# DLRM tower: one field looked up in slices on TensorE, three fields of a tile fetched by SyncE

## Chip, cores and metric

One NeuronCore of a Trainium2 chip runs the kernel. The metric is the device time of one execution in microseconds; three runs of the kernel before lie between 597.44 and 597.53 us, with a median of 597.5.

## What is computed

```python
e = jnp.stack([tbl_0[ids[:, 0]], ..., tbl_31[ids[:, 31]]], axis=1)   # 2048 x 32 x 16
z = jnp.sum(e[:, row, :] * e[:, col, :], axis=2)                    # all 496 pairs of fields
h = jnp.concatenate([z, dense_ctx], axis=1)                         # 2048 x 512
h = jnp.maximum(h @ W_top1 + b_top1, 0.0)
h = jnp.maximum(h @ W_top2 + b_top2, 0.0)
y = h @ W_top3
```

For each of 2048 samples one row of 16 fp32 values is looked up in each of 32 tables. Seventeen tables have 1000 or 1250 rows, six have 12,500, nine have 125,000. The dot products of all pairs and 16 dense values go through three dense layers (512, 256, 1).

## The kernel before, in words

The samples are 16 tiles of 128. The rows of a tile come in two ways.

**By TensorE, the 17 small fields.** A table is split into 125 groups of 10 (or 8) rows. The ids divided by 10 (by 8) are compared with the partition number, which gives a one-hot matrix of groups by samples (`distances` and `onehots` on ScalarE, from `gids`, which SyncE broadcasts for each tile). `look_up` (L624 to L640) then multiplies it with the table, which is kept as three bf16 parts (L638), so that each sample has all rows of its group in PSUM; a matmul before them (L635) adds a large negative number to all but the row that the id names. `pick` on VectorE (L458 to L466) takes the maximum over the rows. The fields come in six rounds, `ROUNDS`, of 3, 3, 2, 2 (tens), 4 and 3 (eights) fields; rounds alternate between two PSUM banks, so a round waits for the pick of the one two before.

**By GpSimd, the 15 large fields.** One indirect DMA (L363) fetches the rows of a field for a tile: 240 gathers, in the order of tiles and of three groups of 7, 5 and 3 fields. They run ahead of the other engines and depend on none.

**Work on a tile.** VectorE multiplies pairs into `prod` in seven steps (`small_products`, L473; `group_with_before`, L482; `circle`, L491; `last_group_inside`, L501) and sums the last 112 pairs itself (`sum_pairs`, L510). The first 384 pairs are summed and transposed by TensorE, three chunks of 128 pairs, each by 16 accumulating transposes (`sum_chunk`, L656); `turn` (L663) transposes the chunk that VectorE summed. `layer1` (L676, four pieces of 128 outputs), `layer2` (L685) and `layer3` (L692) follow one and two tiles later. ScalarE copies between PSUM and SBUF and applies the relus.

**Order.** Each engine runs its own `window(t)`, written by hand, with semaphores between them; windows 2 to 13 are a loop of two (`place` 0: even tile, `place` 1: odd). TensorE's window is chunk 2 and the turn of tile t-1, layer 2 of t-2, layer 1 piece 0 of t-1, layer 3 of t-2, rounds 2 and 3 of t+1, chunk 0 of t, layer 1 piece 1, rounds 4 and 5, chunk 1, piece 2, round 0 of t+2, piece 3, round 1. VectorE's is small_products(t), picks 0 and 1 of t+1, group 0, picks 2 and 3, circle 0, group 1, picks 4 and 5, circle 1, first sums, group 2, last sums. ScalarE's `copy_small(t+1)` (L861) copies the small fields to PSUM for the next small_products, and comes at the end of its window, after all pieces of relu1 and copy_y. SyncE loads gids and the dense values of a tile.

## Time and profile before

| what | value |
|---|---|
| median of three runs | 597.5 us |
| the profiled execution | 596.98 us |
| its span, first to last instruction | 595.1 us |
| TensorE busy in the span | 285.8 us (48%), 2748 matmuls |
| VectorE busy | 250.1 us (42%) |
| ScalarE busy | 146.1 us (25%) |
| GpSimd busy | 236.9 us (40%) |

The span is the time between the first and the last instruction of the profiled execution; 1.9 us of its device time lie around it. Busy shares are means over two very different halves: GpSimd works only in the first 312 us, TensorE almost wholly after 339 us.

### The profile page before, as it was taken

To read this page: it belongs to the slowest core of one execution; us is meant where nothing else is said; L and a number is where in the kernel's file an instruction comes from. 1 tells how busy PE (TensorE), PEld (TensorE's weight loads), DVE (VectorE), ACT (ScalarE), POOL (GpSimd) and SP (SyncE) were. 2 spreads that over 40 slices of the span, in tenths; PEclk is the share of its full clock that TensorE was granted. 3 is DMA by queue.
4 is the path that set the end of the run, shared out by engine and by line. 5 is a ranking of instruction groups with operands and counts; after the bars stand their busy time and mean duration, and the time that the engine had idled before them with its cause. 6 is when DMAs were issued, how large, how long until landed. Compare 5 with 4: busy or idle time off the path is not lost.

```text
span 595.1 us, 7424 instructions
## 1 busy us (share of the span) xinstructions
PE 285.8 (48%) x2748; PEld 264.3 (44%) x2748; DVE 250.1 (42%) x326; ACT 146.1 (25%) x311; POOL 236.9 (40%) x250
## 2 busy tenths in 40 slices
PE   3310100100000001000310399999999999999998
PEld 1200000000000001000300299999999999999987
DVE  6100100000000022000100299988888889988973
ACT  5200100000000021000000155555445544555222
POOL 6777777777777777777770000000000000000000
PEclk9555555555555555555555599999999999999999
DMA  6600100000000000000000011111100111110000
GB/s 154 193 7 7 44 7 7 7 7 6 6 7 8 7 7 6 6 6 6 6 6 1 0 41 39 39 40 38 38 28 12 36 38 38 38 38 1 2 2 1
DMA packets 19036, 14.51 MB, mean 24 GB/s; under 512 B 9727, under 2 KB 16461, under 8 KB 19022
## 3 DMA queue, kind: packets, MB, share of 16 engines
q1 hardware_dynamic: 10284, 11.69, 6.1%
q0 software_dynamic: 7680, 1.98, 3.4%
q10 hardware_dynamic: 1058, 0.66, 0.4%
q8 instruction: 8, 0.13, 0.1%
q14 instruction: 6, 0.05, 0.0%
HBM read 14.24 MB, written 0.08 MB: 24 GB/s over the span
## 4 chain that ended last, share of the span: by engine, by line
PE 44%; another core or an unknown queue 38%; issue 12%; DVE 3%; ACT 1%; SPq 1%; DMA 0%; ACTq 0%; DVEq 0%
PE bank L656 15%; PE bank L676 9%; PE bank L638 9%; PE bank L685 5%; PE bank L635 3%; PE bank L692 1%; DVE emb L463 1%; PE bank L773 1%; PE bank L621 1%; DVE mask L431 1%; DMA tab<-tbl 0%; DVE parts L449 0%; ACT bank L818 0%; DVE prod L473 0%
## 5 line engine op out<-in xcount | busy, mean ns | idle before, releaser
L363 POOL DMA_INDIRECT emb<-tbl,idx x240 | 235.7, 982 | 74.4 <-issue 73.4
L463 DVE TENSOR_REDUCE emb<-bank 128x480 f32 (+5 forms) x96 | 55.1, 588 | 314.1 <-remote 269.1
L638 PE MATMUL bank<-parts,onehot 125*128 125x160 bf16 (+1 forms) x816 | 88.5, 237 | 80.6 <-issue 80.6
L635 PE MATMUL bank<-far_ten,named_ten 100*128 100x160 bf16 x160 | 39.4, 246 | 162.0 <-issue 102.1
L638 PEld LDWEIGHTS bank<-parts,onehot 125*128 125x128 bf16 x816 | 66.9, 102 | 91.0 <-issue 90.5
L656 PE MATMUL bank<-ident,prod 128*128 128x128 f32 x768 | 98.7, 283 | 0.0
L482 DVE TENSOR_TENSOR prod<-emb,bank 128x1904 f32<-128x1904 f32 (+5 forms) x51 | 94.1, 1849 | 0.0
L656 PEld LDWEIGHTS bank<-ident,prod 128*128 128x128 f32 x768 | 92.5, 196 | 0.0
L635 PEld LDWEIGHTS bank<-far_ten,named_ten 100*128 (+1 forms) x160 | 16.2, 102 | 166.2 <-issue 133.6
L676 PE MATMUL bank<-zT,w_sb 128*128 128x128 f32 x480 | 63.6, 276 | 1.4 <-ACT zT L875 1.4
L676 PEld LDWEIGHTS bank<-zT,w_sb 128*128 128x128 f32 x480 | 58.2, 192 | 1.8 <-ACT zT L875 1.8
L853 ACT COPY emb<-emb (+1 forms) x16 | 4.8, 298 | 174.7 <-issue 153.6
L635 PE MATMUL bank<-far_eight,named_eight 70*128 70x128 bf16 x112 | 25.5, 228 | 37.3 <-issue 37.3
L473 DVE TENSOR_TENSOR prod<-bank,emb 128x2176 f32<-128x2176 f32 x16 | 38.8, 2424 | 8.8 <-ACT bank L861 8.0
L881 ACT ACTIVATE h1T<-bank,b_sb 128x128 f32<-128x128 f32 x60 | 22.0, 367 | 73.2 <-PE bank L676 73.2
L847 ACT ACTIVATE onehot<-distance,one 125x1152 bf16<-125x1152 bf16 (+1 forms) x30 | 35.8, 1196 | 0.0
L510 DVE TENSOR_REDUCE z_last<-prod 128x22 f32<-128x352 f32 (+3 forms) x32 | 34.8, 1087 | 2.2
L837 ACT ACTIVATE distance<-gids,minus_row 125x1152 bf16<-125x1152 f16 (+1 forms) x30 | 34.4, 1194 | 0.1
L685 PE MATMUL bank<-h1T,w_sb 128*128 128x128 f32 x240 | 29.2, 275 | 0.0
L685 PEld LDWEIGHTS bank<-h1T,w_sb 128*128 128x128 f32 x240 | 28.0, 192 | 0.0
L635 PEld LDWEIGHTS bank<-far_eight,named_eight 70*128 (+1 forms) x112 | 11.1, 99 | 37.8 <-issue 37.8
L868 ACT COPY bank<-emb 128x112 f32 (+3 forms) x32 | 7.8, 242 | 67.1 <-issue 63.0
(71 smaller groups left out, 141.3 us busy)
## 6 DMA issues: line engine op xcount, KB each, us to landing
gids<-small_ids_f SPq DMA_DIRECT2D x16, 544.0 KB
emb<-tbl,idx POOLq DMA_INDIRECT x240
w_sb<-w SPq DMA_DIRECT2D x1, 1024.0 KB
w_sb<-w SPq DMA_DIRECT2D x1, 512.0 KB
tab<-tbl SPq DMA_DIRECT2D x7, 56.0 KB
tab<-tbl SPq DMA_DIRECT2D x5, 70.0 KB
tab<-tbl ACTq DMA_DIRECT2D x5, 70.0 KB
z_last<-dense SPq DMA_DIRECT2D x16, 8.0 KB
```

Of the source, the lines that this page charges most:

```text
L363: nc.gpsimd.indirect_dma_start(emb[:, t, at:at + D], None, tables[f], bass.IndirectOffsetOnAxis(ap=idx[:, t, f:f + 1], axis=0)).then_inc(d ...
L463: nc.vector.tensor_reduce(emb_at(t, SMALL_PLACE + first, n).rearrange("p a x -> p (a x)"), bank[:, from_bank, 0:width_of(r)].rearrange("p ...
L473: nc.vector.tensor_tensor(prod[:, 0:PAIR_AT[1] * D].rearrange("p (k x) -> p k x", k=SHIFTS), strided(bank[:, E_BANK, 0:S * D], [[0, SHIFTS ...
L482: return nc.vector.tensor_tensor(prod[:, at * D:(at + n * a) * D].rearrange("p (j i d) -> p j i d", j=n, d=D), strided(emb_at(t, PLACES[g] ...
L510: nc.vector.tensor_reduce(z_last[:, place, first - SUM_AT:end - SUM_AT], prod[:, first * D:end * D].rearrange("p (a d) -> p a d", d=D), AX ...
L635: nc.tensor.matmul(look, named[0:rows, bass.ts(t, P)], far[0:rows, field * w:(field + 1) * w], start=True, stop=False)
L638: mm = nc.tensor.matmul(look, onehot[:, place, i, :], parts[:, k, CAND_AT[i] * D:CAND_AT[i + 1] * D], start=False, stop=(k == PARTS - 1))
L656: mm = nc.tensor.matmul(bank[:, Z_BANK + place, c * P:(c + 1) * P], v[:, d, :], ident[:], start=(d == 0), stop=(d == D - 1), is_transpose= ...
L676: mm = nc.tensor.matmul(bank[:, H1_BANK + n % 2, 0:P], w1_sb[:, c, n * P:(n + 1) * P], zT[:, place, c, :], start=(c == 0), stop=(c == CHUN ...
L685: mm = nc.tensor.matmul(bank[:, H2_BANK, m * P:(m + 1) * P], w2_sb[:, c, m * P:(m + 1) * P], h1T[:, c, :], start=(c == 0), stop=(c == H1 / ...
L837: nc.scalar.activation(distance[:, first * P:(first + n) * P].rearrange("p (f j n) -> p f j n", f=n, n=SUB), gids[0:ROWS, place, :].rearra ...
L847: nc.scalar.activation(onehot[:, place, first:first + n, :].rearrange("p f b -> p (f b)"), distance[:, first * P:(first + n) * P], ACT.Rel ...
```

## The change

Field 26 has 12,500 rows. For tiles 3, 5, ... 15 it is looked up on TensorE: its table is ten slices of 1250 rows, each with a one-hot matrix of its own, and 1 + 10 x 3 matmuls of 160 columns accumulate into one place of round 3's bank. `pick_sliced` takes its maximum. SyncE loads the table over the fp32 copy of the small ones (`tab`), TensorE and ScalarE split it into three bf16 parts in four rounds (three of 480 columns, one of 160) in windows 0 and 1, and ScalarE makes the one-hots in odd windows (`apart`, `onehot_slices`, 1280 columns each) from `sids`, which SyncE broadcasts.

SyncE fetches fields 29, 30 and 31 of tile 14: 128 samples x 3 rows of 64 bytes, each by a DMA of its own whose source row comes from a register; one load puts the ids of four samples into registers. Twenty samples are fetched before the windows, then 12, 12, 12 and nine times 8. GpSimd skips these ten gathers: 230 are left.

For odd tiles up to 13, VectorE sums chunk 2 (its first `sum_pairs` has 150 sums instead of 22) and TensorE turns it with one transpose. `pick` reads PSUM as row by row and no longer with an element's candidates side by side. gids are loaded one window before their use, not two. The order in the windows of TensorE and ScalarE is new.

```diff
+SLICED = 26
+LOOKED = [f for f in range(F) if VOCABS[f] == 1250] + [f for f in range(F) if VOCABS[f] == 1000]
+FETCHED = [29, 30, 31]
+FETCHED_TILE = TILES - 2
+LARGE = [SLICED] + [f for f in range(F) if f not in LOOKED + [SLICED] + FETCHED]
...
+TEN_FIELDS = LOOKED[0:TENS] + [SLICED]
...
+SLICES = VOCABS[SLICED] // (ROWS * SLOTS)
+SLICED_ROUND, SLICED_COL = 3, 320
+FIRST_SLICED = 3
+SLICE_ROUNDS = [(0, 3), (3, 3), (6, 3), (9, 1)]
...
-TURN_SUMS = 3
+TURN_SUMS = 2
...
+FETCHES = [20, 12, 12, 12] + [8] * 9 + [0]
+AT_ONCE = 4
@@ -315,15 +375,50 @@
+            sp.wait_ge(tab_copied, 2 * len(ROUNDS))
+            rows_of_slices = tables[SLICED].rearrange("(s p c) d -> p s (c d)", p=ROWS, c=SLOTS)
+            table = tab[:, 0:SLICES * SLOTS * D].rearrange("p (s x) -> p s x", s=SLICES)
+            sp.dma_start(table[0:EVEN, :, :], rows_of_slices[0:EVEN, :, :]).then_inc(table_loaded, 16)
+            sp.dma_start(table[EVEN:ROWS, :, :], rows_of_slices[EVEN:ROWS, :, :]).then_inc(table_loaded, 16)
...
+            def fetch(k):
+                first = sum(FETCHES[:k])
+                for at0 in range(first, first + FETCHES[k], AT_ONCE):
+                    _, rows = nc.values_load_multi_w_load_instructions(
+                        fetched_ids[:, at0:at0 + AT_ONCE, :], engines=[mybir.EngineType.SP],
+                        min_val=0, max_val=VOCABS[FETCHED[0]] - 1,
+                        skip_runtime_bounds_check_because="an id is a row number of its table")
+                    for k_, row_of in enumerate(rows):
+                        b, i = at0 + k_ // len(FETCHED), k_ % len(FETCHED)
+                        at = (PLACES[1] + i) * D
+                        sp.dma_start(emb[b:b + 1, FETCHED_TILE, at:at + D],
+                                     tables[FETCHED[i]][bass.ds(row_of, 1), :]).then_inc(fetched[i], 16)
+            sp.wait_ge(slices_stored, 16)
+            load_sids(FIRST_SLICED)
+            sp.wait_ge(fetched_ids_loaded, 16)
+            sp.wait_ge(distance_made, stretches_done(1, len(STRETCHES) - 1))
+            load_gids(3)
+            fetch(0)
             for t in range(2, TILES):
-                if t + 1 < TILES:
-                    sp.wait_ge(distance_made, stretches_done(t - 1, len(STRETCHES) - 1))
-                    load_gids(t + 1)
                 sp.wait_ge(summed, chunks_done(t - 2, CHUNKS - 1))
                 load_dense(t)
+                if t + 2 < TILES:
+                    sp.wait_ge(distance_made, stretches_done(t, len(STRETCHES) - 1))
+                    load_gids(t + 2)
+                if t % 2 == 0 and FIRST_SLICED < t + 1 < TILES:
+                    sp.wait_ge(slices_apart, sliced_before(t + 1))
+                    load_sids(t + 1)
+                if t <= FETCHED_TILE:
+                    fetch(t - 1)
@@ -351,9 +446,14 @@
+                        if t == FETCHED_TILE and f in FETCHED:
+                            continue
+                        if f == SLICED and t >= FIRST_SLICED and t % 2 == FIRST_SLICED % 2:
+                            continue
@@ -461,9 +567,16 @@
                 nc.vector.tensor_reduce(
-                    emb_at(t, SMALL_PLACE + first, n).rearrange("p a x -> p (a x)"),
-                    bank[:, from_bank, 0:width_of(r)].rearrange("p (x c) -> p x c", c=CANDS[first]),
+                    emb_at(t, SMALL_PLACE + first, n).rearrange("p a (f d) -> p (a f) d", d=D),
+                    bank[:, from_bank, 0:width_of(r)].rearrange("p (f c d) -> p f d c", c=CANDS[first], d=D),
                     AX.X, ALU.max).then_inc(picked, 1)
...
@@ -511,27 +624,37 @@
...
                     pick(t + 1, 2)
+                    if apart:
+                        dve.wait_ge(looked, rounds_done(t + 1, SLICED_ROUND))
+                        pick_sliced(t + 1)
                     pick(t + 1, 3)
...
-                    dve.wait_ge(summed, chunks_done(t - 1, TURN_SUMS - 1))
+                    if place == 1:
+                        dve.wait_ge(summed, chunks_done(t - 1, TURN_SUMS))
...
+                    for field in fetched:
+                        dve.wait_ge(field, 16 * P)
...
-                sum_pairs(t, place, SUM_AT, PAIR_AT[5])
@@ -638,15 +761,55 @@
+                if apart and r == SLICED_ROUND:
+                    look = bank[:, to_bank, SLICED_COL:SLICED_COL + SLOTS * D]
+                    at = TEN_FIELDS.index(SLICED) * SLOTS * D
+                    nc.tensor.matmul(look, named_ten[0:ten_rows, bass.ts(t, P)],
+                                     far_ten[0:ten_rows, at:at + SLOTS * D], start=True, stop=False)
+                    for k in range(SLICES):
+                        for i in range(PARTS):
+                            mm = nc.tensor.matmul(look, sliced[:, k, :], slice_parts[:, i, k, :],
+                                                  start=False, stop=(k == SLICES - 1 and i == PARTS - 1))
...
+                nc.tensor.matmul(left, ident[0:ROWS, 0:ROWS], tab[:, slice_cols_of(r)], start=True, stop=False)
+                pe.wait_ge(slice_firsts, r + 1)
+                nc.tensor.matmul(left, minus_ident_bf[0:ROWS, 0:ROWS],
+                                 slice_parts[:, 0, first:first + n, :].rearrange("p s x -> p (s x)"),
+                                 start=False, stop=True).then_inc(slice_rests, 1)
...
+                pe.wait_ge(slice_seconds, r + 1)
+                nc.tensor.matmul(left, ident[0:ROWS, 0:ROWS], tab[:, slice_cols_of(r)], start=True, stop=False)
+                for i in range(PARTS - 1):
+                    mm = nc.tensor.matmul(left, minus_ident_bf[0:ROWS, 0:ROWS],
+                                          slice_parts[:, i, first:first + n, :].rearrange("p s x -> p (s x)"),
+                                          start=False, stop=(i == PARTS - 2))
+                mm.then_inc(slice_rests, 1)
...
+                    if apart is not None and r == SLICED_ROUND:
+                        pe.wait_ge(slices_made, apart + 1)
+                    look_up(t, place, r, apart=apart is not None)
@@ -665,6 +828,8 @@
                 pe.wait_ge(z_summed, sums_done(t, SUMS - 1))
+                if place == 1:
+                    turn(place, 2)
@@ -693,22 +858,36 @@
+                if before == 0:
+                    first_rest_of_slices(0)
+                    second_rest_of_slices(0)
+                if place == 1:
+                    sum_chunk(t - 1, 1 - place, 2, GROUP1_STEP)
+                elif before > 1:
+                    layer2(t - 2)
+                if before == 1:
+                    second_rest_of_slices(2)
                 if before > 0:
-                    sum_chunk(t - 1, 1 - place, 2, GROUP1_STEP)
                     turn_sums(t - 1, 1 - place, loads)
+                if before == 1:
+                    first_rest_of_slices(3)
+                if look:
+                    look_up_rounds(t + 1, 1 - place, (2, 3), apart)
                 if before > 1:
-                    layer2(t - 2)
-                if before > 0:
-                    layer1(t - 1, 1 - place, 0)
-                if before > 1:
-                    layer3(t - 2)
-                if look:
-                    look_up_rounds(t + 1, 1 - place, (2, 3))
+                    if place == 1:
+                        layer2(t - 2)
+                    else:
+                        layer3(t - 2)
+                if before == 1:
+                    second_rest_of_slices(3)
                 sum_chunk(t, place, 0, SMALL_STEP)
                 if before > 0:
-                    layer1(t - 1, 1 - place, 1)
+                    if before > 1 and place == 1:
+                        layer3(t - 2)
+                    layer1(t - 1, 1 - place, 0)
...
@@ -716,20 +895,26 @@
                 if before == 0:
-                    pe.wait_ge(named_made, 3)
+                    pe.wait_ge(named_made, 4)
                     turn_masks(2)
+                    first_rest_of_slices(1)
                 sum_chunk(t, place, 1, CIRCLE0_STEP)
                 if before > 0:
-                    layer1(t - 1, 1 - place, 2)
+                    layer1(t - 1, 1 - place, 1)
                 else:
+                    second_rest_of_slices(1)
                     pe.wait_ge(named_made, 6)
                     turn_masks(3)
                 if ahead:
                     look_up_rounds(t + 2, place, (0,))
                 if before > 0:
-                    layer1(t - 1, 1 - place, 3)
+                    layer1(t - 1, 1 - place, 2)
                 if ahead:
                     look_up_rounds(t + 2, place, (1,))
+                if before > 0:
+                    layer1(t - 1, 1 - place, 3)
+                if before == 0:
+                    first_rest_of_slices(2)
@@ -848,6 +1032,41 @@
...
+            def apart(t, k):
+                act.wait_ge(sids_loaded, 16 * (k + 1))
+                act.wait_ge(looked, rounds_done(t - 2, SLICED_ROUND))
+                nc.scalar.activation(
+                    sliced[:].rearrange("p s (j n) -> p s j n", n=SUB),
+                    sids[0:ROWS, :].rearrange("p (j s n) -> p s j n", s=SLICES, n=SUB),
+                    ACT.Abs, bias=minus_row[0:ROWS, :]).then_inc(slices_apart, 1)
+            def onehot_slices(k):
+                act.wait_ge(slices_apart, k + 1)
+                at = sliced[:].rearrange("p s b -> p (s b)")
+                nc.scalar.activation(at, at, ACT.Relu, bias=one[0:ROWS, :], scale=-1.0).then_inc(slices_made, 1)
@@ -891,41 +1110,65 @@
                 if ahead:
                     distances(t + 2, place, 0, loads)
-                    distances(t + 2, place, 1, loads)
-                if before > 0:
-                    copy_z(t - 1, 1 - place)
-                if before > 1:
+                if before == 1:
+                    slice_second_of(2)
+                    slice_third_of(2)
+                if before > 1 and place == 0:
                     relu2(t - 2, 0)
                     relu2(t - 2, 1)
                 if before > 0:
-                    relu1(t - 1, 0)
+                    copy_z(t - 1, 1 - place)
+                if ahead:
+                    distances(t + 2, place, 1, loads)
+                if before == 0:
+                    for r in range(len(SLICE_ROUNDS)):
+                        slice_first_of(r)
+                    slice_second_of(0)
                 if ahead:
                     onehots(t + 2, place, 0)
+                if before == 0:
+                    slice_third_of(0)
+                if before == 1:
+                    slice_second_of(3)
                 copy_group(t, 0, GROUP0_STEP)
-                if before == 0:
+                if before == 1:
+                    slice_third_of(3)
+                if before > 1 and place == 1:
+                    relu2(t - 2, 0)
+                    relu2(t - 2, 1)
+                if slices is not None:
+                    apart(t + 2, slices)
+                if before > 0:
+                    relu1(t - 1, 0)
+                else:
                     copy_named(1)
                 if ahead:
                     onehots(t + 2, place, 1)
-                if before > 0:
-                    relu1(t - 1, 1)
-                else:
+                if before == 0:
                     copy_named(2)
+                    slice_second_of(1)
                 copy_group(t, 1, GROUP1_STEP)
+                if slices is not None:
+                    onehot_slices(slices)
                 if before == 0:
+                    slice_third_of(1)
                     copy_named(3)
                 if look:
                     wrap(t + 1)
                 if before > 0:
-                    relu1(t - 1, 2)
-                    relu1(t - 1, 3)
+                    relu1(t - 1, 1)
                 if before > 1:
                     copy_y(t - 2)
+                if before > 0:
+                    relu1(t - 1, 2)
                 if look:
                     copy_small(t + 1)
+                if before > 0:
+                    relu1(t - 1, 3)
```

**TensorE at the start of an even window**, before. L656 is a chunk, L663 the turn, L685 layer 2, L676 a piece of layer 1, L692 layer 3, L635 and L638 the look-up (here round 2). Rows of registers and their waits are left out in all four pieces.

```order
L656 MATMUL bank<-ident,prod 128x128 [waits made]
L656 MATMUL bank<-ident,prod 128x128 x15
L663 MATMUL bank<-ident,z_last 128x128 [waits dense_loaded1]
L685 MATMUL bank<-h1T,w_sb 128x128 [waits h1_done]
L685 MATMUL bank<-h1T,w_sb 128x128 x7
L676 MATMUL bank<-zT,w_sb 128x128 [waits h1_done]
L676 MATMUL bank<-zT,w_sb 128x128 x3
L692 MATMUL bank<-h2T,w_sb 1x128 [waits h2_done]
L635 MATMUL bank<-far_ten,named_ten 128x160
L638 MATMUL bank<-parts,onehot 128x160 x3
```

And of the change (L850 layer 2, L826 turns, L758 and L761 look-up, L767 and L771 the sliced one, L857 layer 3, L819 a chunk, L841 layer 1):

```order
L850 MATMUL bank<-h1T,w_sb 128x128 [waits h1_done]
L850 MATMUL bank<-h1T,w_sb 128x128 x7
L826 MATMUL bank<-ident,z_last 128x128 [waits z_summed]
L826 MATMUL bank<-ident,z_last 128x128 [waits dense_loaded1]
L758 MATMUL bank<-far_ten,named_ten 128x160
L761 MATMUL bank<-parts,onehot 128x160 x3
...
L767 MATMUL bank<-far_ten,named_ten 128x160
L771 MATMUL bank<-slice_parts,sliced 128x160 x30
L857 MATMUL bank<-h2T,w_sb 1x128 [waits h2_done]
L819 MATMUL bank<-ident,prod 128x128 x15
L841 MATMUL bank<-zT,w_sb 128x128 [waits h1_done]
L841 MATMUL bank<-zT,w_sb 128x128 x3
```

Chunk 2 has gone from even windows, rounds 2 and 3 stand behind layer 2 and the two turns, and layer 1 behind chunk 0.

**ScalarE at the end of an even window**, before: wrap, two pieces of relu1, copy_y, copy_small; the last row is the next window's first distance.

```order
L853 COPY emb<-emb 128x128
L881 ACTIVATE h1T<-bank,b_sb 128x128 [waits h1_ready] x2
L892 COPY y<-bank 1x128
L861 COPY bank<-emb 128x272
L837 ACTIVATE distance<-gids,minus_row 125x1152 [waits onehot_made,gids_loaded1]
```

And of the change:

```order
L1072 COPY emb<-emb 128x128
L1100 ACTIVATE h1T<-bank,b_sb 128x128 [waits h1_ready]
L1111 COPY y<-bank 1x128
L1100 ACTIVATE h1T<-bank,b_sb 128x128 [waits h1_ready]
L1080 COPY bank<-emb 128x272
L1100 ACTIVATE h1T<-bank,b_sb 128x128 [waits h1_ready]
L1021 ACTIVATE distance<-gids,minus_row 125x1152 [waits onehot_made,gids_loaded1]
```

copy_small (L1080) stands directly behind the third piece of relu1 (L1100), the fourth piece behind it.

## Rows read from the trace of the kernel before

**Rows 1.** By stretch: us; PE, PEld, DVE, ACT, POOL busy (count); clock; DMA; GB/s.

```profile
450.00:500.00 50.00, 50.00 (x534) 48.69 (x534) 44.38 (x49) 25.99 (x57) 0.00 (x0) 1.00 0.10 34
550.00:595.00 45.00, 41.40 (x382) 38.93 (x381) 30.63 (x37) 11.93 (x41) 0.00 (x0) 1.00 0.01 1
```

**Rows 2.** The chain in order of time: chunk 2 of tiles 1 and 2.

```profile
361.17 1.84 PE bank L656 x16
...
377.26 1.85 PE bank L656 x16
```

**Rows 3.** Costliest groups: the gathers; then GpSimd in order of time, the last two.

```profile
L363 POOL DMA_INDIRECT emb<-tbl,idx x240 | 235.7, 982 | 74.4 <-issue 73.4
...
309.61 1.10 POOL L363 DMA_INDIRECT emb<-tbl,idx  x1 [0.30 <-issue]
311.02 1.10 POOL L363 DMA_INDIRECT emb<-tbl,idx  x1 [0.30 <-issue]
```

**Rows 4.** TensorE in order of time, among the gathers and after.

```profile
79.63 0.26 PE L638 MATMUL bank<-parts,onehot 125*128 125x128 bf16 x1 [2.54 <-issue]
...
82.43 0.26 PE L638 MATMUL bank<-parts,onehot 125*128 125x128 bf16 x1 [2.54 <-issue]
...
339.71 0.53 PE L638 MATMUL bank<-parts,onehot 125*128 125x128 bf16 x3
```

**Rows 5.** TensorE in order of time, one window (turn, layers, rounds, chunks).

```profile
459.41 0.27 PE L663 MATMUL bank<-ident,z_last 128*128 128x128 f32 x1
...
461.31 1.06 PE L676 MATMUL bank<-zT,w_sb 128*128 128x128 f32 x8
...
462.29 0.60 PE L692 MATMUL bank<-h2T,w_sb 128*1 128x128 f32 x4
...
462.82 0.24 PE L635 MATMUL bank<-far_ten,named_ten 100*128 100x160 bf16 x1
...
463.95 2.01 PE L656 MATMUL bank<-ident,prod 128*128 128x128 f32 x16
...
465.80 1.06 PE L676 MATMUL bank<-zT,w_sb 128*128 128x128 f32 x8
...
466.69 0.22 PE L635 MATMUL bank<-far_eight,named_eight 70*128 70x128 bf16 x1
...
468.29 2.02 PE L656 MATMUL bank<-ident,prod 128*128 128x128 f32 x16
...
472.81 0.23 PE L635 MATMUL bank<-far_ten,named_ten 100*128 100x160 bf16 x1
```

**Rows 6.** ScalarE in order of time: strided copy, then plain cast, of 512 columns.

```profile
14.88 1.03 ACT L818 COPY bank<-tab 125x512 f32<-125x512 f32 x1
15.94 0.59 ACT L822 CAST parts<-bank 125x512 bf16<-125x512 f32 x1
```

**Rows 7.** VectorE in order of time, the same window.

```profile
467.91 1.24 DVE L463 TENSOR_REDUCE emb<-bank 128x512 f32 x2 [0.68 <-PE bank L638]
...
469.52 0.52 DVE L510 TENSOR_REDUCE z_last<-prod 128x22 f32<-128x352 f32 x1
...
471.78 1.65 DVE L510 TENSOR_REDUCE z_last<-prod 128x90 f32<-128x1440 f32 x1
474.12 2.42 DVE L473 TENSOR_TENSOR prod<-bank,emb 128x2176 f32<-128x2176 f32 x1 [0.69 <-ACT bank L861]
476.46 1.21 DVE L463 TENSOR_REDUCE emb<-bank 128x480 f32 x2
```

**Rows 8.** ScalarE in order of time: relu1 of the last piece.

```profile
473.01 0.37 ACT L881 ACTIVATE h1T<-bank,b_sb 128x128 f32<-128x128 f32 x1 [1.41 <-PE bank L676]
```

**Rows 9.** Groups by shape, 350 to 550 us: picks of 480 columns (busy us, mean ns).

```profile
L463 DVE TENSOR_REDUCE emb<-bank 128x480 f32 x24 | 14.6, 648 | 0.0
```

**Rows 10.** SyncE in order of time: a load among the gathers, one in a window.

```profile
25.00 0.70 SPq L315 DMA_DIRECT2D w_sb<-w  x1
...
475.81 0.33 SPq L298 DMA_DIRECT2D z_last<-dense  x1
```

185 lines of the change are left out of this document (131 added, 54 removed).

## Prediction

> **What bounds the kernel now.** I read the busy time by stretch first, then the gathers, then one steady window engine by engine. In the second half TensorE is busy for all of 50 us in 50 at full clock, VectorE for 44.4 of them [rows 1]: the steady windows are TensorE's, one every 16.1 us [rows 2]. In the first half neither works much. GpSimd issues 240 gathers, busy 235.7 us plus 74.4 us of gaps, 1.29 us each on average; the last ones start 1.40 us apart, at 309.6 and 311.0 [rows 3]. While they run, two matmuls of TensorE with nothing to wait for start 2.80 us apart, and three of them fit into 0.53 us from 339.7 on [rows 4]. What holds the instructions back I can't see. But 240 x 1.40 us from the first gather at 3 us ends at 339, where the slow pace ends: I read the first part as 1.40 us per gather, and the rest as windows. So the sum has three terms: gathers removed, work added between the release and the steady state, and what a pair of windows costs.
>
> **Gathers removed.** Ten: seven of field 26, three of tile 14. At 1.40 us each, the pace that explains 339, 14.0 us; at the average of 1.29 us [rows 3], 12.9. I take 14.0. Should the crowding at the end of POOL vanish, it could be a few us more; at least nothing in the rows makes it less than 12.9.
>
> **The table split of field 26.** A wide round is two fp32 products of 480 columns and three bf16 ones. Eight instructions, four products of 128 columns, advance TensorE by 0.89 us (465.80 to 466.69), 1.74 ns a column, so 0.83 us for 480; sixteen bf16 ones of 160 columns take 1.13 us (462.82 to 463.95), 0.071 us each, so 0.21 us for 480 [rows 5]. A round costs 2.3 us, the narrow last one 0.8. The first round's seven instructions (an fp32 product counts twice) run among the gathers, where each displaces another at 2.8 us [rows 4]; and the earlier release takes five more away (14.0 / 2.8). These twelve come after the release at about 0.11 us: 1.3 us. The other rounds are 2.3 + 2.3 + 0.8 = 5.4 us behind the release, and one round trip to ScalarE, whose cast of 512 columns takes 0.59 us [rows 6], has no cover in window 1: 0.7 us. Sum: 7.4 us, with 4 if they fit into waits that windows 0 and 1 have now, 10 if they run at half clock. Its other parts (the constants for one more field, the second store of ids, the table load) lie under the gathers, which hide them as long as TensorE is behind its instructions and not behind data.
>
> **A pair of windows, TensorE's work.** A sliced look-up is 31 matmuls at 0.071 us, 2.2 us. Odd tiles lose one chunk of sixteen transposes, 1.85 us (463.95 to 465.80), and get one turn, 0.1 us (459.41 to the start of layer 2) [rows 5]. Net +0.47 us a pair, 3.3 us over the seven. If TensorE stayed busy, this would be all.
>
> **A pair of windows, VectorE's chain.** VectorE sums chunk 2 of odd tiles instead: 128 sums more in its first reduction. The reductions of 22 and of 90 sums take 0.52 and 1.65 us [rows 7], 16.6 ns a sum, so +2.13 us. On average it has the time: 5.6 us idle in 50 [rows 1] are 3.6 us a pair. But the new order makes it a link in a circle. The chain from an even window through the odd one back to it, each piece from a row:
>
> - Third piece of layer 1 to small_products: PE starts its next work at 472.81, ScalarE's relu1 is at 473.01, and VectorE starts the products at 474.12 [rows 5, 7, 8], 1.3 us. In the new order copy_small directly follows this relu1, so 1.2 us.
> - small_products and pick 0: 2.34 us to the start of the pick (474.12 to 476.46) [rows 7], 0.65 us for it [rows 9], together 3.0.
> - TensorE then: rounds 2 and 3 1.13, layer 2 1.8, chunk 0 1.85, layer 3 0.53, layer 1 0.89, round 4 (four of seven fields in 1.60) 0.91: 7.1 us [rows 5].
> - Pick 4 (0.3 us after its round) to the end of the last sum, 467.91 to 473.43, 5.52 us [rows 7], plus the 2.13: 7.95 us.
> - small_products and pick 0 of the even window: 3.0 us. VectorE comes to them late, since it has just finished.
> - TensorE: rounds 2 and 3 with the slices 3.34, layer 3 0.53, chunk 0 1.85, layer 1 0.89, rounds 4 and 5 1.60, chunk 1 1.85, layer 1 0.89, round 0 0.85, layer 1 0.89: 12.7 us.
>
> The sum is 1.2 + 3.0 + 7.1 + 7.95 + 3.0 + 12.7 = 34.95 us a pair against 2 x 16.1 = 32.2 now. Before, the rounds 2 and 3 come 5.3 us into a window (from 1.85 us ahead of 459.41 to 462.82) and the pick they need is long there; now they come after 2.6 us in an even window and 2.0 in an odd one, and what was behind them (layer 1, piece 0) has gone to after chunk 0. In an even window TensorE also meets layer 2 first, right after the relu of the last layer 1 piece that it needs; this 0.6 us lies beside the longer wait for the pick. So +2.75 us a pair, and seven pairs (windows 1 and 2 up to 13 and 14) make 19.3 us. Both ends: 0.47 us a pair if the circle never closes, 3.8 if each wait in the loops adds 0.2 us. The clock does not add to it: with TensorE at 41.4 of 45 us the granted clock is still 1.00 [rows 1].
>
> **ScalarE and SyncE.** ScalarE's two passes over 1280 columns every second window, about 2.7 us, fit: it is busy 26 of 50 us [rows 1]; I cost them at nothing, and where that cover is gone relu1 and with it small_products come later. SyncE fetches 24 rows of 64 B in a window (36 in three). Its loads now take 0.33 us each in a window, 0.70 among the gathers [rows 10]. 24 x 0.38 (with the step between) is 9 us of 17, and the ids load waits for it less than a window, so nothing; the first 60 fetches lie under the gathers. I have no row of a fetch by a register; 0.65 us each would fill the windows (rival 3).
>
> **Sum.** 597.0 (the profiled execution: a span of 595.1 and 1.9 around it) - 14.0 + 7.4 + 19.3 = 609.7. The median of the runs is 0.5 us above the profiled execution: 610.2 us.
>
> **A layout that may cost more.** pick now reads PSUM 64 B apart, it read neighbours before. ScalarE's copy of 512 columns from SBUF 64 B apart takes 1.03 us, the cast of 512 neighbours 0.59 [rows 6]; TensorE reads chunks 64 B apart at 0.116 us for 128 columns, neighbours at 0.111 [rows 5], no penalty to speak of. I take none for VectorE, which needs an element every 1.04 ns, slower than TensorE's 0.9. The Trainium skill speaks against this in "Advanced Engine Details and Errata", section Memory Cachelines: PSUM has lines of two fp32 values, and a new line with each access costs; and it speaks for it in "VectorE: DVE Perf Modes", Mode 1x: the plain mode makes no assumption on strides. No row here shows a strided pick. Rival 2 is what the first would give.
>
> **Rivals.**
> 1. *The circle stays open, TensorE stays the bound*: 597.0 - 14.0 + 7.4 + 3.3 + 0.5 = 594.2 us, faster. For it: VectorE's idle time, and a TensorE busy all the time now. Against it: the chain above, each link of which is in the code. It decides as soon as a pair's chain is under 32.7 us, if for instance small_products starts 2.3 us earlier than I have it. 26%.
> 2. *Strided picks at two cycles an element*: 2496 elements a window (ten fields of 160, seven of 128) at 1.04 ns more are 2.6 us. VectorE's own work is 14.7 us a window (16.1 less the 1.4 it waits), so 2 x (14.7 + 2.6) + 2.13 + 0.4 + 0.5 of waits = 37.6 us a pair: 7 x 5.4 = 37.8 instead of 19.3, 628.7 us. 12%.
> 3. *SyncE is late with its own loads*: at two slots of 0.70 us a fetch, 324 fetches behind the release take 454 us against 210 of windows; 650 us or more. It decides from 0.65 us. 5%.
> 4. *Gains and losses cancel* within 0.2% (what a measurement of this kernel can tell from no change), 597.5 +- 1.2: a circle of 33.3 us a pair. 2%.
>
> My own case, 603 to 618 by the ends of its terms, has 55%. Slower by over 0.2% is 55 + 12 + 5 = 72%. The range leaves rivals 2 and 3 out and takes in rival 1: 592 to 620.
>
> **What the profile would show.** The last gather start near 297, and matmuls at full pace from 325: else the first term is wrong. In the windows: even ones of about 18.5 us with a wait of TensorE for the pick before rounds 2 and 3 of over 1 us, odd ones of 16.5; VectorE's longer reduction at 2.65 us, and no wait of it before small_products of even tiles. TensorE busy at 100% there makes rival 1 right; picks of 480 over 1 us make rival 2 right; TensorE or ScalarE waiting for ids or dense loads, rival 3. A release that moves by other than 13 to 14 us would mean that gathers are not what times it.

## The result, and the profile after

The changed kernel takes 614.63 us (median of 8 runs, 614.1 to 615.52), the kernel before 597.53 (8 runs, 597.12 to 598.2): a ratio of 1.0287, 95% interval 1.0276 to 1.0298. It is slower by 17.1 us; the forecast was 610.2. The profiled execution has a span of 613.5 us against 595.1, and I follow these 18.4 us through the trace.

**The gathers.** GpSimd's group of gathers among the costliest, to be held against [rows 3]:

```profile
L463 POOL DMA_INDIRECT emb<-tbl,idx x230 | 225.5, 980 | 71.9 <-issue 70.9 <-DMA idx<-ids 1.0
```

The last of the 230, on GpSimd in order of time:

```profile
298.42 0.94 POOL L463 DMA_INDIRECT emb<-tbl,idx  x1 [0.30 <-issue]
```

It starts at 298.42, where 297 was foretold. TensorE's first matmul after it:

```profile
299.04 1.96 PE L797 MATMUL bank<-tab,ident 125*125 125x480 f32 x2 [68.43 <-issue]
```

From there 34 matmuls start within 6.8 us, and then the slow pace comes back until the release. So the 2.80 us between matmuls of [rows 4] are not TensorE's pace through the whole first part: it stands still for long (68.43 us here; 91.44 us before 221.73 in the kernel before) and runs bursts between.

**The marks.** TensorE of the changed kernel in order of time: the last slow matmul among the gathers and the first two that come together, then chunk 0 (L819, 16 transposes) of windows 2, 4 and 14, with two waits between:

```profile
325.05 0.26 PE L744 MATMUL bank<-ident_bf,mask 128*70 128x128 bf16 x1 [1.14 <-issue]
325.76 0.41 PE L744 MATMUL bank<-ident_bf,mask 128*70 128x128 bf16 x2 [0.45 <-issue]
...
363.70 2.07 PE L819 MATMUL bank<-ident,prod 128*128 128x128 f32 x16
...
393.42 2.05 PE L850 MATMUL bank<-h1T,w_sb 128*128 128x128 f32 x16 [1.91 <-ACT h1T L1100]
...
397.47 0.24 PE L758 MATMUL bank<-far_ten,named_ten 110*128 110x160 bf16 x1 [1.78 <-DVE emb L569]
...
401.38 2.07 PE L819 MATMUL bank<-ident,prod 128*128 128x128 f32 x16
...
577.89 2.07 PE L819 MATMUL bank<-ident,prod 128*128 128x128 f32 x16
```

The same marks in the kernel before (L656 is its chunk):

```profile
339.42 0.39 PE L638 MATMUL bank<-parts,onehot 125*128 125x128 bf16 x2 [0.41 <-issue]
...
367.39 2.01 PE L656 MATMUL bank<-ident,prod 128*128 128x128 f32 x16
...
399.58 2.01 PE L656 MATMUL bank<-ident,prod 128*128 128x128 f32 x16
...
560.51 2.01 PE L656 MATMUL bank<-ident,prod 128*128 128x128 f32 x16
```

The release, by which I mean the start from which matmuls follow each other at full pace, comes 13.7 us earlier, at 325.76 against 339.42 (foretold: 14.0). From all these starts follows the ledger of the span:

| stretch | before, us | after, us | difference |
|---|---|---|---|
| start to the release | 339.42 | 325.76 | -13.7 |
| release to chunk 0 of window 2 | 27.97 | 37.94 | +10.0 |
| window 2 to 4, the first pair | 32.19 | 37.68 | +5.5 |
| window 4 to 14, five pairs | 160.93 | 176.51 | +15.6 |
| window 14 to the end | 34.59 | 35.61 | +1.0 |

The gain is there and is more than given back. Busy time in a steady stretch, with the columns of [rows 1]:

```profile
450.00:500.00 50.00, 47.66 (x506) 45.46 (x504) 43.74 (x47) 28.86 (x57) 0.00 (x0) 1.00 0.17 47
```

TensorE, before busy all the time, idles 2.3 us in 50, at a granted clock that stays 1.00. One pair, in TensorE's order of time (L758 begins a look-up, L850 is layer 2, L771 the slices, L819 a chunk):

```profile
449.84 0.24 PE L758 MATMUL bank<-far_ten,named_ten 110*128 110x160 bf16 x1 [0.37 <-DVE emb L569]
...
464.74 2.05 PE L850 MATMUL bank<-h1T,w_sb 128*128 128x128 f32 x16 [0.46 <-ACT h1T L1100]
...
468.11 0.24 PE L758 MATMUL bank<-far_ten,named_ten 110*128 110x160 bf16 x1 [1.10 <-DVE emb L569]
...
469.32 2.24 PE L771 MATMUL bank<-slice_parts,sliced 125*128 125x160 bf16 x30
...
472.02 2.07 PE L819 MATMUL bank<-ident,prod 128*128 128x128 f32 x16
```

VectorE's in the same stretch (L586 small_products, L569 picks, L623 sums):

```profile
446.80 2.42 DVE L586 TENSOR_TENSOR prod<-bank,emb 128x2176 f32<-128x2176 f32 x1 [0.56 <-ACT bank L1080]
449.14 1.21 DVE L569 TENSOR_REDUCE emb<-bank 128x480 f32 x2
...
457.44 1.24 DVE L569 TENSOR_REDUCE emb<-bank 128x512 f32 x2 [1.60 <-PE bank L761]
...
459.03 2.65 DVE L623 TENSOR_REDUCE z_last<-prod 128x150 f32<-128x2400 f32 x1
...
464.99 2.42 DVE L586 TENSOR_TENSOR prod<-bank,emb 128x2176 f32<-128x2176 f32 x1
467.32 1.21 DVE L569 TENSOR_REDUCE emb<-bank 128x480 f32 x2
```

TensorE waits for the pick at 449.84 (0.37 us) and at 468.11 (1.10 us), as foretold; the long reduction takes 2.65 us; small_products of the even tile, at 464.99, waits for nothing, since VectorE comes straight from its sums, while that of the odd tile waits for copy_small. The six legs of the circle, predicted and measured: 1.2 and 1.18, 3.0 and 3.04 (446.80 to 449.84), 7.1 and 7.29, 7.95 and 7.86, 3.0 and 3.12 (464.99 to 468.11), 12.7 and 12.83. They add up to 35.32 us, the distance of the same instruction in neighbouring pairs. That alone proves nothing, since each leg is measured to where the next begins; what can be tested is that the two waits for a pick stand where the circle has them, and what the experiments below take out of single legs.

**SyncE.** Its DMAs in order of time (L356 dense, L352 slice ids, L401 fetches; the look-up ids go out between, right behind each dense load):

```profile
341.49 0.37 SPq L356 DMA_DIRECT2D z_last<-dense  x1
...
343.48 17.20 SPq L401 DMA_DIRECT2D emb<-tbl  x36
360.73 0.37 SPq L356 DMA_DIRECT2D z_last<-dense  x1
...
362.73 16.85 SPq L401 DMA_DIRECT2D emb<-tbl  x36
379.63 0.37 SPq L356 DMA_DIRECT2D z_last<-dense  x1
...
380.51 0.43 SPq L352 DMA_DIRECT2D sids<-small_ids_f  x1
```

ScalarE's first pass over the slice ids, in windows 3 and 7:

```profile
384.88 1.36 ACT L1060 ACTIVATE sliced<-sids,minus_row 125x1280 bf16<-125x1280 f16 x1 [4.25 <-DMA sids<-small_ids_f]
...
454.80 1.36 ACT L1060 ACTIVATE sliced<-sids,minus_row 125x1280 bf16<-125x1280 f16 x1 [1.17 <-DMA sids<-small_ids_f]
```

This I had not foreseen. A turn is what SyncE does from one dense load to the next. Three turns of 36 fetches take 19.2, 18.9 and 19.6 us, and windows are shorter; the slice ids are issued at 380.51, and ScalarE starts on them at 384.88, after a wait of 4.25 us. Behind it, in the first pair, relu1 is late for layer 2 (1.91 us at 393.42) and the pick for the rounds (1.78 us at 397.47).

### The profile page after: what moved, and what is told of

Read it like the earlier page. It is cut to its first block, busy times and chain, and to the rows that moved or that the text cites. A ratio compares the mean times of both kernels' runs of the same rounds, so it can differ in the third digit from the quotient of the medians.

```text
span 613.5 us, 8949 instructions
## 1 busy us (share of the span) xinstructions
PE 299.1 (49%) x2888; PEld 269.7 (44%) x2888; DVE 266.6 (43%) x335; ACT 167.1 (27%) x337; POOL 226.7 (37%) x240
## 4 chain that ended last, share of the span: by engine, by line
another core or an unknown queue 40%; PE 25%; issue 16%; DVE 8%; SPq 6%; DMA 2%; ACT 2%; DVEq 1%; ACTq 0%
PE bank L819 7%; PE bank L761 5%; PE bank L841 4%; SPq L401 4%; DVE prod L586 2%; PE bank L771 2%; DVE emb L569 2%; DVE prod L595 2%; PE bank L758 2%; PE bank L850 2%; DMA sids<-small_ids_f 1%; PE bank L857 1%; SPq L394 1%; PE bank L960 1%
## 5 line engine op out<-in xcount | busy, mean ns | idle before, releaser
L463 POOL DMA_INDIRECT emb<-tbl,idx x230 | 225.5, 980 | 71.9 <-issue 70.9
L569 DVE TENSOR_REDUCE emb<-bank 128x480 f32 (+5 forms) x96 | 54.3, 586 | 310.9 <-remote 247.1
L761 PE MATMUL bank<-parts,onehot 125*128 125x160 bf16 (+1 forms) x816 | 85.8, 235 | 69.8 <-issue 69.8
L761 PEld LDWEIGHTS bank<-parts,onehot 125*128 125x128 bf16 x816 | 66.1, 101 | 75.5 <-issue 75.1
L758 PE MATMUL bank<-far_ten,named_ten 110*128 110x160 bf16 x160 | 38.8, 242 | 111.0 <-issue 100.7
L819 PE MATMUL bank<-ident,prod 128*128 128x128 f32 x656 | 82.7, 279 | 5.0 <-issue 5.0
L819 PEld LDWEIGHTS bank<-ident,prod 128*128 128x128 f32 x656 | 77.7, 195 | 5.5 <-issue 5.5
L758 PEld LDWEIGHTS bank<-far_ten,named_ten 110*128 (+1 forms) x160 | 16.1, 100 | 117.2 <-issue 112.2
L841 PE MATMUL bank<-zT,w_sb 128*128 128x128 f32 x480 | 64.5, 279 | 0.7 <-ACT zT L1094 0.7
L841 PEld LDWEIGHTS bank<-zT,w_sb 128*128 128x128 f32 x480 | 58.0, 192 | 2.2 <-issue 1.3
L623 DVE TENSOR_REDUCE z_last<-prod 128x90 f32<-128x1440 f32 (+4 forms) x32 | 49.7, 1553 | 2.2
L1100 ACT ACTIVATE h1T<-bank,b_sb 128x128 f32<-128x128 f32 x60 | 22.0, 366 | 80.6 <-PE bank L841 80.4
L586 DVE TENSOR_TENSOR prod<-bank,emb 128x2176 f32<-128x2176 f32 x16 | 38.7, 2420 | 4.0 <-ACT bank L1080 3.4
L758 PE MATMUL bank<-far_eight,named_eight 70*128 70x128 bf16 x112 | 25.7, 229 | 28.0 <-issue 27.9
L797 PE MATMUL bank<-tab,ident 125*125 125x480 f32 (+1 forms) x8 | 4.4, 642 | 69.6 <-issue 68.4
L1021 ACT ACTIVATE distance<-gids,minus_row 125x1152 bf16<-125x1152 f16 (+1 forms) x30 | 35.9, 1204 | 0.4
L850 PE MATMUL bank<-h1T,w_sb 128*128 128x128 f32 x240 | 30.2, 279 | 4.7 <-ACT h1T L1100 4.7
L797 PEld LDWEIGHTS bank<-tab,ident 125*125 125x125 f32 x8 | 1.4, 218 | 70.4 <-issue 69.1
L850 PEld LDWEIGHTS bank<-h1T,w_sb 128*128 128x128 f32 x240 | 27.9, 192 | 6.0 <-ACT h1T L1100 5.3
```

Of the source, the lines that this page charges most:

```text
L463: nc.gpsimd.indirect_dma_start(emb[:, t, at:at + D], None, tables[f], bass.IndirectOffsetOnAxis(ap=idx[:, t, f:f + 1], axis=0)).then_inc(d ...
L569: nc.vector.tensor_reduce(emb_at(t, SMALL_PLACE + first, n).rearrange("p a (f d) -> p (a f) d", d=D), bank[:, from_bank, 0:width_of(r)].re ...
L586: nc.vector.tensor_tensor(prod[:, 0:PAIR_AT[1] * D].rearrange("p (k x) -> p k x", k=SHIFTS), strided(bank[:, E_BANK, 0:S * D], [[0, SHIFTS ...
L623: nc.vector.tensor_reduce(z_last[:, place, first - SUM_AT:end - SUM_AT], prod[:, first * D:end * D].rearrange("p (a d) -> p a d", d=D), AX ...
L758: nc.tensor.matmul(look, named[0:rows, bass.ts(t, P)], far[0:rows, field * w:(field + 1) * w], start=True, stop=False)
L761: mm = nc.tensor.matmul(look, onehot[:, place, i, :], parts[:, k, CAND_AT[i] * D:CAND_AT[i + 1] * D], start=False, stop=(k == PARTS - 1))
```

## The experiments

Each run's time stands beside that of the kernel before on the same chip (597.3 to 597.7). To read "pair": the distance of the same instruction two windows on. The edits are to the changed kernel; the two kernels with the fetches alone start from the kernel before.

**Fetches alone.** The kernel before, with the three fetched fields; the load of look-up ids stays where it was in the loop, and the fetches go behind each turn:

```diff
 for t in range(2, TILES):
     if t + 1 < TILES:
         sp.wait_ge(distance_made, stretches_done(t - 1, len(STRETCHES) - 1))
         load_gids(t + 1)
+    if t == 2:
+        fetch(0)
     sp.wait_ge(summed, chunks_done(t - 2, CHUNKS - 1))
     load_dense(t)
+    if t <= FETCHED_TILE:
+        fetch(t - 1)
```

> The kernel before with nothing but the fetches of fields 29 to 31 of tile 14 by SyncE (237 gathers). If a gather is worth 1.40 us of release, and SyncE's fetches cost the windows nothing because its loads are issued two windows ahead here: 597.5 - 4.2 = 593.3 us, matmuls at full pace from about 335. If the number of gathers does not time the release: 597.5. If 36 fetches in a window make SyncE's own loads late, the first three windows are longer by 1 to 3 us each: 595 to 600.

Measured: 622.35 us, ratio 1.0419 (1.0402 to 1.0437). All three expectations missed, by 22 us and more. SyncE in order of time (L307 dense, L344 fetches, L303 look-up ids):

```profile
345.43 0.37 SPq L307 DMA_DIRECT2D z_last<-dense  x1
346.95 17.18 SPq L344 DMA_DIRECT2D emb<-tbl  x36
364.17 0.37 SPq L303 DMA_DIRECT2D gids<-small_ids_f  x1
```
ScalarE's first use of the ids (L876) in order of time:

```profile
368.05 2.29 ACT L876 ACTIVATE distance<-gids,minus_row 125x1152 bf16<-125x1152 f16 x2 [10.13 <-DMA gids<-small_ids_f]
```

In the kernel before, ids go out 0.4 us behind the dense load, at 348.91. Here 36 fetches of 17.18 us stand between: they go out at 364.17, and the window that needs them waits 10.13 us; another such wait, at 410.21, is 8.22 us. The change is different in just this: its ids go out ahead of the fetches. (The kernel before and the change both issue the ids of tile t+2 right behind the dense load of tile t, 0.4 us after it, at 348.91 and 341.91. So their ids go out equally early, and "one window before their use, not two", as I described the change, is wrong.) So rival 3 of the prediction was real, in a form I had not thought of: a fetch takes 0.41 us (and the four-sample id read some 1.2 us more per twelve), far under my 0.65, and the time is still 25 us above the kernel before, 29 above the same fetches in the next experiment, when a load with a due time is queued behind them.

Not all of it is waiting. In two stretches TensorE's granted clock falls to its lower level, 0.50 (1.2 of 2.4 GHz), here the first:

```profile
365.00:375.50 10.50, 4.56 (x27) 3.74 (x28) 0.23 (x1) 5.74 (x10) 0.00 (x0) 0.52 0.17 54
```

From the end of each wait to the next chunk 0 it is 4.64 and 4.07 us, where the kernel before has 2.64 (461.31 to 463.95): an estimated 3.4 of the 29 us are the clock's.

**Fetches alone, in the order of the change.** The same, with ids ahead of the fetches:

```diff
+sp.wait_ge(distance_made, stretches_done(1, len(STRETCHES) - 1))
+load_gids(3)
+fetch(0)
 for t in range(2, TILES):
-    ...
-    load_gids(t + 1)
     sp.wait_ge(summed, chunks_done(t - 2, CHUNKS - 1))
     load_dense(t)
+    if t + 2 < TILES:
+        sp.wait_ge(distance_made, stretches_done(t, len(STRETCHES) - 1))
+        load_gids(t + 2)
     if t <= FETCHED_TILE:
         fetch(t - 1)
```

> The kernel before plus the three fetched fields alone (237 gathers), as in the first experiment, but with SyncE's work in the order of the change: each turn loads dense, then the ids for the look-up of two windows on, and only then fetches its rows. Theory (the 25 us of the first experiment came from look-up ids queued behind fetches, and not from the fetches as such): 597.4 less 3 x 1.40 = 593.2 us, at most 595 if the three turns of 36 fetches delay the dense and id loads a little; last gather starts near 308. Rival (fetches on SyncE cost by themselves, in any order): 600 us or more.

Measured: 593.35 us against 597.33, ratio 0.9932 (0.9918 to 0.9946): **faster than both kernels.** TensorE in order of time at the release:

```profile
335.23 0.39 PE L677 MATMUL bank<-parts,onehot 125*128 125x128 bf16 x2 [0.41 <-issue]
```

Busy time in a steady stretch, columns as in [rows 1]:

```profile
445.40:478.90 33.50, 33.50 (x353) 32.64 (x352) 30.13 (x35) 17.49 (x37) 0.00 (x0) 1.00 0.11 35
```

The release moved from 339.42 to 335.23, 4.2 us or 3 x 1.40, and TensorE is busy all of the time. SyncE's long turns are there as well (dense loads at 345.42, 364.67, 383.56, 402.70), and hardly anybody waits for them: the one wait for ids is 0.51 us, at 406.83. The ids of a turn now go out before its fetches and not behind them.

**No fetches in the change.**

```diff
-sp.wait_ge(fetched_ids_loaded, 16)
-fetch(0)
-        if t <= FETCHED_TILE:
-            fetch(t - 1)
-if t == FETCHED_TILE and f in FETCHED:
-    continue
```

> The changed kernel without the fetches, 233 gathers. The release goes 4.2 us later. The sliced ids (sids) then reach ScalarE without its wait of 4.25 us in the first pair of windows and of 1.2 to 1.3 us in the later ones. If the steady pair of 35.3 us is the circle through VectorE alone, it stays 35.0 to 35.3 and only the first pair falls from 37.7 to that: 614.6 + 4.2 - 2.4 = 616.4 us. If SyncE is what makes the pairs long, they fall to 32.7 and the time to about 600.

Measured: 615.38 us, ratio 1.0297 (1.0281 to 1.0312), with a pair of 35.32 us as before (layer 2, sixteen matmuls, at 380.89, 416.21 and 451.52 on its chain), the first pair too (chunk 0 at 366.44 and 401.76). So the pair has nothing to do with fetches, and the three gathers that they save give 0.75 us of 4.2.

**Picks 0 and 1 ahead of small_products,** so that TensorE's rounds 2 and 3 no longer wait behind 2.34 us of products:

```diff
 def window(t, place, ...):
+    if look and before > 0:
+        pick(t + 1, 0)
+        pick(t + 1, 1)
     small_products(t, before > 0)
-    if look:
+    if look and before == 0:
```

> The changed kernel with picks 0 and 1 of the next tile ahead of small_products on VectorE, in all windows but the first. The work is the same. Circle: rounds 2 and 3 no longer wait for small_products, the pair goes from 35.3 to about 33.3 us (TensorE's 32.7 and the 0.6 of layer 2 behind its relu), 614.6 - 7 x 2.0 = 601 us. VectorE's load as the bound: no change, 614 to 616, since it has the same instructions.

Measured: 604.55 us, ratio 1.0114 (1.0099 to 1.013); the pair is 33.50 us (chunk at 433.43, 466.93, 500.43). No work was taken away, and 10 us went: it is the circle, not VectorE's load.

**The turn undone:** chunk 2 of odd tiles is again transposed in the window after, and VectorE sums 90 columns there in place of 150.

```diff
-if place == 1:
-    dve.wait_ge(summed, chunks_done(t - 1, TURN_SUMS))
+dve.wait_ge(summed, chunks_done(t - 1, TURN_SUMS))
 ...
-sum_pairs(t, place, SUM_AT + (1 - place) * P, PAIR_AT[5])
+sum_pairs(t, place, SUM_AT + P, PAIR_AT[5])
 ...
-if place == 1:
-    turn(place, 2)
 ...
-if place == 1:
+if before > 0:
     sum_chunk(t - 1, 1 - place, 2, GROUP1_STEP)
-elif before > 1:
+if place == 0 and before > 1:
     layer2(t - 2)
```

> The changed kernel with chunk 2 of odd tiles back on TensorE: VectorE loses 2.13 us a pair, TensorE gains 1.74. Circle with the early rounds as its cause: the odd tile's sums end in time, but TensorE's own 34.4 us and its wait for pick 0 in odd windows make 34.9 us a pair, 0.4 less than now: 612 us. VectorE's load as the cause: 35.3 - 2.1 = 33.2 us a pair, 600 us.

Measured: 611.33 us, ratio 1.0231 (1.0216 to 1.0247), pair 35.01 us (chunks at 454.19 and 489.21), VectorE busy 41.5 us in 450 to 500 in place of 43.7. VectorE lost 2.2 us of work in 50, and a pair got shorter by only 0.3: what it saved in the circle TensorE took up with its 16 transposes.

**One slice in place of ten:**

```diff
-for k in range(SLICES):
+for k in range(1):
     for i in range(PARTS):
         mm = nc.tensor.matmul(look, sliced[:, k, :], slice_parts[:, i, k, :],
-                              start=False, stop=(k == SLICES - 1 and i == PARTS - 1))
+                              start=False, stop=(i == PARTS - 1))
```

> The changed kernel, in which the look-up of field 26 runs over one slice in place of ten (4 matmuls of 80 columns in place of 31; the rest, the table's split, the ids, the pick, is all there; what it looks up in the other nine slices is left out). Theory (circle: the slice matmuls lie on it, 27 x 0.11 = 3.0 us a pair): pair 35.32 - 2.9 = 32.4 us, and 614.6 - 6.5 x 2.9 = 595 to 596 us. Rival (VectorE's load or the SyncE ids set the pair): 612 us or more.

Measured: 602.46 us, ratio 1.0087 (1.0073 to 1.01). My expectation took 0.11 us for a slice matmul without a row. In the change, thirty take 2.17 us to the start of what follows (469.32 to 471.49), here three take 0.31 (465.23 to 465.54): 1.86 us for 27, 0.069 each. 35.32 - 1.86 = 33.46, and the pair is 33.44:

```profile
445.76 0.24 PE L758 MATMUL bank<-far_ten,named_ten 110*128 110x160 bf16 x1 [0.37 <-DVE emb L569]
...
464.03 0.24 PE L758 MATMUL bank<-far_ten,named_ten 110*128 110x160 bf16 x1 [1.10 <-DVE emb L569]
...
479.20 0.24 PE L758 MATMUL bank<-far_ten,named_ten 110*128 110x160 bf16 x1 [0.37 <-DVE emb L569]
```

The same instruction at 445.76 and 479.20, with the waits of 0.37 and 1.10 us that it has in the change: the same circle, shorter by one leg. The first pair gained nothing (37.79 us): the granted clock is at 0.50 there from 393.3 to 396.6, right after a wait of 1.91 us for relu1.

**Picks first and one slice** (both edits above):

> Picks 0 and 1 ahead of small_products, and the look-up of field 26 over one slice in place of ten (what it looks up in the other nine is left out). Theory (with picks first the circle is open and TensorE's and VectorE's own work sets the pair: VectorE 30.8 us, TensorE 31.5 us): pair 31.5 to 32.3 us, 604.55 - 6.5 x 1.5 = 594 to 597 us. Rival (33.4 us, which both the one-slice run and the picks-first run show, is a bound of something else, such as SyncE or ScalarE): pair 33.4 us and 602 us or more.

Measured: 594.85 us, ratio 0.9956 (0.9943 to 0.997); the pair is 31.63 us (dense loads at 442.81 and 474.44). By stretch:

```profile
445.00:478.00 33.00, 32.54 (x342) 31.45 (x341) 32.19 (x35) 20.22 (x40) 0.00 (x0) 1.00 0.18 59
```

33.4 us was no bound of anything: with the circle open VectorE is busy 32.19 us of 33 and TensorE 32.54; now their own work counts. Even so this kernel, with most of the slices left out, is 1.5 us slower than the fetches alone. That is not the slices' doing: its first two pairs are 37.27 and 33.10 us, 7.1 us more than two of 31.63, with a wait of 7.29 us for the slice ids behind SyncE's long turns and the clock at 0.50 from 387.6 to 391.0.

**Where the fetches stand, with picks first.** Three runs. The first spreads the three turns of 36 fetches over every other turn, the second has none (the edit of "no fetches" on top of "picks first"), the third spreads them over the other parity:

```diff
-FETCHES = [20, 12, 12, 12] + [8] * 9 + [0]
+FETCHES = [20, 8, 12, 8, 12, 8, 12] + [8] * 6 + [0]
```

> The kernel with picks 0 and 1 ahead of small_products (604.55 us, pair 33.50 us), with the three turns of 36 fetches no longer in a row but every other one, ahead of none of the slice-id loads. Theory (three turns of 19.2 us in SyncE's queue against windows of some 17 us put the slice ids 4.3 us late once, near 385 us, and that is lost): 601 to 603 us, the wait on sids near 385 us down from 4.3 us to under 2. Rival (the lateness is covered by the circle and costs nothing): 604.5 us as before.

> Picks 0 and 1 ahead of small_products, and no fetches (233 gathers). Theory: the release comes 3 x 1.40 = 4.2 us later, the late slice ids of the first pair (some 3 to 4 us) are gone, the pair stays at 33.5 us: 604 to 606 us. Rival (fetches cost nothing after the release): 604.55 + 4.2 = 608.8 us. Rival (they cost in every pair): pair under 33.3 us and less than 603 us.

```diff
-FETCHES = [20, 12, 12, 12] + [8] * 9 + [0]
+FETCHES = [20, 12, 8, 12, 8, 12] + [8] * 7 + [0]
```

> Picks 0 and 1 ahead of small_products, with the turns of 36 fetches on the very turns that load slice ids (12, 8, 12, 8, 12 samples from turn 2 on), so that each id load has a turn of 24 fetches ahead of it in SyncE's queue; the last spread had it the other way round and took 609.2 us. Theory (a turn of 36 fetches, 19.2 us, is longer than a window, and what counts is whether an id load comes behind it): the wait on sids near 385 us, 6.8 us with the fetches in a row, falls under 3 us, and the time from 604.55 to 600 to 603 us. Rival (the number of long turns counts, not their place): 604 us or more.

Measured: 609.20 us (1.0198, 1.018 to 1.0217), 604.00 (1.0114, 1.0098 to 1.0129) and 600.33 (1.0041, 1.0027 to 1.0055). The first went the wrong way: the text says that the long turns stand ahead of no slice-id load, but entry k of the list is fetched in turn k + 1, and so each of the three stood right ahead of one. ScalarE's first pass over the slice ids, in order of time, with the fetches in a row (the picks-first run):

```profile
385.33 1.36 ACT L1063 ACTIVATE sliced<-sids,minus_row 125x1280 bf16<-125x1280 f16 x1 [6.78 <-DMA sids<-small_ids_f]
```

In the first spread:

```profile
382.22 1.36 ACT L1063 ACTIVATE sliced<-sids,minus_row 125x1280 bf16<-125x1280 f16 x1 [4.30 <-DMA sids<-small_ids_f]
...
418.70 1.36 ACT L1063 ACTIVATE sliced<-sids,minus_row 125x1280 bf16<-125x1280 f16 x1 [3.89 <-DMA sids<-small_ids_f]
...
454.23 1.36 ACT L1063 ACTIVATE sliced<-sids,minus_row 125x1280 bf16<-125x1280 f16 x1 [4.57 <-DMA sids<-small_ids_f]
```

In the third run:

```profile
380.81 1.36 ACT L1063 ACTIVATE sliced<-sids,minus_row 125x1280 bf16<-125x1280 f16 x1 [1.75 <-DMA sids<-small_ids_f]
...
414.77 1.36 ACT L1063 ACTIVATE sliced<-sids,minus_row 125x1280 bf16<-125x1280 f16 x1 [2.22 <-DMA sids<-small_ids_f]
```

One wait of 6.78 us, three of 4.3, 3.89 and 4.57, and none over 2.3. The same 128 samples cost 4.7 us more or 4.2 less by their place. For the first spread the waits are only part of it, since its clock falls twice, from 391.9 to 395.3 and from 463.6 to 467.0; a stretch of the first:

```profile
392.00:395.00 3.00, 3.00 (x20) 2.94 (x19) 3.00 (x3) 1.44 (x4) 0.00 (x0) 0.50 0.01 1
```

From layer 2 to the next chunk 0 it is 7.63 us both times (390.76 to 398.39, 462.77 to 470.40), where the picks-first run, at 1.00, has 6.00 (393.86 to 399.86): an estimated 3.3 us of the 4.7. So the run shows less cleanly what waiting alone costs; the third run has no such fall. From no fetches to well-placed ones it is 3.7 us, nearly the 3 x 1.40 that the gathers are worth.

**The same spread in the change itself:**

> The changed kernel itself, its picks in their place, with the turns of 36 fetches on the turns that load slice ids (12, 8, 12, 8, 12 samples from turn 2 on). Theory (the part of the loss that I had not foreseen is SyncE's three long turns in a row: first pair 37.7 us against 35.3 later, and the slice ids 4.3 us late): first pair 35.3 to 35.8 us, 614.6 - 2.4 = 612 us, the later pairs still 35.3 us. Rival (the long first pair is something of the first windows that has nothing to do with SyncE): 614.6 us. Rival (SyncE also delayed windows 0 and 1, as it did with picks first, where 4.2 us came back): 610.5 us.

Measured: 612.36 us, ratio 1.0247 (1.0233 to 1.026), 2.3 us less than the change. TensorE at chunk 0 of windows 2 and 4:

```profile
363.11 2.07 PE L819 MATMUL bank<-ident,prod 128*128 128x128 f32 x16
...
398.43 2.07 PE L819 MATMUL bank<-ident,prod 128*128 128x128 f32 x16
```

The first pair is 35.32 us, as all the others are, where it was 37.68. The rest of the time did not move.

**No split:**

```diff
+nc.vector.memset(slice_parts[:], 0.0).then_inc(slice_firsts, 1)
 ...
-first_rest_of_slices(0)
-second_rest_of_slices(0)
 ...
-slice_second_of(2)
-slice_third_of(2)
 ...
```

> The changed kernel without the split of field 26's table into three parts: its parts are set to zero in one memset ahead of everything, and the nine copies and the TensorE passes of the split are left out (so field 26 of the odd tiles comes out as zero); loads, slice look-ups and picks stay. Theory (the split costs 7.4 us behind the release, as predicted): from 614.6 to 607 us. Rival (behind dense of tile 2, issued at 341.5 us, the first windows are set by SyncE's three turns of 36 fetches, which stay): at most what lies ahead of that issue is saved, 610 to 612 us.

Measured: 609.83 us, ratio 1.0211 (1.0191 to 1.0231): 4.8 us less. TensorE:

```profile
357.97 2.07 PE L820 MATMUL bank<-ident,prod 128*128 128x128 f32 x16
...
395.91 2.07 PE L820 MATMUL bank<-ident,prod 128*128 128x128 f32 x16
```

Chunk 0 of window 2 comes at 357.97 in place of 363.70, 5.7 us earlier. The dense load of tile 2 goes out at 335.96 in place of 341.49, so 5.5 of these 5.7 lie ahead of it, and behind it nearly nothing was saved, though the end of the split stood there: the first pair stays long (37.94, of which an estimated 0.3 is the clock, at 0.50 from 388.4 to 391.7: from chunk 0 to the late look-up, 357.97 to 392.01, it is 34.04 us, in the change 33.77). The time is next to the rival's 610 and nearly 3 us from the theory's 607. The rival has the size right but not the cause. From the release to chunk 0 of window 2 no engine waits for a DMA, in this run or in the change; where the split stood, TensorE now waits for VectorE's picks:

```profile
337.82 0.24 PE L759 MATMUL bank<-far_ten,named_ten 110*128 110x160 bf16 x1 [1.90 <-DVE emb L570]
...
354.06 0.24 PE L759 MATMUL bank<-far_ten,named_ten 110*128 110x160 bf16 x1 [1.57 <-DVE emb L570]
```

VectorE goes from one instruction to the next without a wait from 334.79 to 356.9. Its work is what covers the later rounds. (The split is twelve copies on ScalarE, three for each of four rounds, not nine as I wrote.)

## Why the prediction was right in kind and short by 4.4 us

- **Gathers removed**: 14.0 foretold, 13.7 in the trace. The pace of 1.40 us a gather is what releases TensorE, though the last gather itself moved by 12.6 us only (311.02 to 298.42); with three fewer gathers it moved by 3.5 us and the release by 4.2. That TensorE, with nothing to wait for, is held back until 240 x 1.40 us are over was a reading of one trace; it now stands in four (240, 237, 233 and 230 gathers: 339.42, 335.23, 329.67 and 325.76 us). Why it is so, no run shows. The pace of 2.80 us for each matmul, from which I took that the earlier release moves five of them behind it, does not hold through the first part.
- **The split, 7.4**: 4.8 us in the runs, 5.7 in the trace. Over by about 2 us: the rounds behind the dense load of tile 2 turned out to be covered, by VectorE's work. For the one uncovered round trip to ScalarE that I put at 0.7 us the trace has two waits, 0.54 and 1.13. Part of what was left is the clock: after the release it stays at 0.50 for 5.9 us (to 331.7; before: 3.8, to 343.2), and the first wide fp32 product takes 1.81 us at 330.14, the next, at 1.00, 1.01 at 337.13.
- **The pair, +2.75 us**: +3.14. The mechanism stands in every run that touches it: take 1.86 us off one leg and the pair loses 1.88; take 2.34 us of products out of two legs (picks first) and it drops to 33.50, where TensorE is busy 98.6 of 100 us; do both and VectorE and TensorE bind at 31.63. The size was off by 0.37 us, in the legs of TensorE (7.29 for 7.1, 12.83 for 12.7) and in the second pick (3.12 for 3.0). Over five pairs that is 1.9 us. Up to window 2 the trace has 4.3 us beyond the split, where half a circle of mine would have been 1.4 and a whole one 2.75; how they divide between the first slices and the new order I did not separate.
- **"I cost them at nothing"** is the step that failed, for SyncE. I compared the average, 24 fetches in 17 us, and passed over the three turns of 36 with the words "36 in three". They take 19 us with the id reads, and behind them stands the slice-id load, which is needed in the very next window. The price is the 2.36 us of the first pair, shown by the run that only moves the long turns. For ScalarE the zero holds as far as the trace shows: in no steady pair is it a link beyond its relus and copy_small.
- **Windows 14 on**: +1.0 us that I had no term for.
- **The sum as a whole**: against the terms the trace is 0.3 us over for the gathers, 1.7 under for the split, 1.9 over in the five pairs, 2.7 over in the first, some 1.5 over up to window 2 (with a whole pair's 2.75 counted there) and 1.0 over at the end, 5.7 in all. The medians say 4.4, because I put the profiled execution 0.5 us under the median and this one is 0.65 above it. So the misses partly cancel: too much for the split hides a quarter of what was missing elsewhere.
- **Rival 1**, a TensorE that stays busy (26%), fell by its own condition: the circle would have had to be under 32.7 us. "Picks first" is nearly this rival; it comes to a pair of 33.50 and not 32.65, and to 604.55 us.
- **Rival 2**, strided picks at two cycles an element, is dead. Picks of 480 columns by shape, against [rows 9]:

```profile
L569 DVE TENSOR_REDUCE emb<-bank 128x480 f32 x22 | 13.3, 648 | 0.0
```

648 ns with elements 64 B apart, 648 ns before as neighbours. Of the two rules of the Trainium skill that I weighed, the one in "VectorE: DVE Perf Modes", section Mode 1x, agrees with the rows; the one in "Advanced Engine Details and Errata", section Memory Cachelines, does not show in these reductions; its sentence on a slowdown in PSUM names matmuls, and I had carried it over to VectorE.
- **Rival 3** at its price (0.65 us a fetch) is wrong, at 0.41; as a queue it is half the truth, above.

By parts: seven gathers of field 26 fewer are worth 9.8 us; they cost 16.8 us with picks first and the fetches spread (600.33 - 593.35 + 9.8) and 28.8 in the change's own order (612.36 - 593.35 + 9.8). Three gathers of tile 14 fewer are worth 4.2 us and cost, in a good order, nothing. The change joins both, with an order that gives 3.4 of those 4.2 back. The best kernel found is the fetches alone, 593.35 us; the best with slices is 600.33.

## What to carry to other kernels

Where two in-order engines feed each other twice in a round, average idle time says nothing: write down the circle leg by leg, and price each edit by the legs it lies on. Such a sum came out within 0.4 us of 35, and it also names the cheap cure, here two picks moved ahead of a long product. A queue of cheap transfers is to be judged by the turn with the most of them and by what is due behind it, not by its mean: 0.41 us a fetch cost nothing, 2 us or 29 us by what stood next in line.

## What the runs showed of the hardware

- A fetch through a register by SyncE is issued every 0.41 us in the windows, and reading twelve ids takes 1.0 us and some dead time beside. Before the release it is ten times slower: from 200.38 us on, 30 of the first 60 take 123.92 us, 4.1 us each, as SyncE's row for that stretch has it:

```profile
200.38 123.92 SPq L401 DMA_DIRECT2D emb<-tbl  x30
```

- ScalarE, which waits for the load of 320 KB of slice ids, starts 4.4 us after its issue (380.51 to 384.88), right behind one of 544 KB (the look-up ids) issued 0.46 us ahead. The other order of the two I did not try.
- In the change TensorE's granted clock stays 1.00 from 332 us on, through waits of 1.91 and 1.78 us in the first pair and of 2.3 us in 50 later. Waits as long do not always leave it there. In three variants it falls to 0.50 for 3 to 4 us right after a wait of 1.91 us for relu1 (no split, one slice, the first spread, there twice), in a fourth after one of 3.63 us for one-hots (picks first and one slice). With the ids behind the fetches it falls during waits of 9.13 and 7.34 us and stays down for 10 and 7. What one such fall costs by the rows above is 0.3 to 2 us. A variant's time can therefore hold a loss that its edit did not aim at.
